# Experts in slots of 128 rows, two resident sets of weights, outputs added in DRAM

## The edit

A slot has 128 rows, and there are 39 of them. In the hidden products the rows are stationary and 512 columns of weights stream; the hidden activations are turned by 16 transposes a slot. Each expert's weights are loaded once, in the order of the experts, into the half of one buffer that the expert before last has left; TensorE reads from a table which half a slot uses and which expert it waits for, and the streamed operand's address contains that value. VectorE alone cuts the weights of experts 1 to 7. The product of gate and up and its low part are made by GpSimd. A slot row carries two values more, the token's number and its weight, which makes it 2,064 bytes; therefore the scatter runs in two rounds of 16. ScalarE weighs a slot's output, and GpSimd adds it to a DRAM array, `token_sums`, with an indirect transfer that accumulates, one after the other. That array was set to the tokens' values before; at the end it is copied to the output. The routing tables grow to 40 slots. Rows of a slot that no token fills add to rows behind the last token.

The diff, cut to its core (lines that are removed stand in the listing above):

```diff
-SLOT = 256
+SLOT = 128
+ROW = 2 * D + 4
...
+        XS = nc.dram_tensor("slot_rows", [NSLOT * SLOT, ROW // 2], I32)
...
+        ACC = nc.dram_tensor("token_sums", [NT * P + P, D], F32)
...
+        WBIG = R12[:, :].bitcast(F16)
+        EVEN, ODD = 32768, 0
+        ZT = [R1[:, 12288 + 512 * n:12800 + 512 * n].bitcast(F16) for n in range(2)]
+        zin = [R1[:, 13312 + 516 * n:13312 + 516 * n + ROW // 2] for n in range(2)]
+        SIDX = R1[:, 14400:14440].bitcast(I32)
+        SWT = R1[:, 14440:14480]
...
+            at = (ODD if e % 2 else EVEN) + (c % 4) * 6 * CH + (c // 4) * 2 * CH
+            return WBIG[:, at:at + CH], WBIG[:, at + CH:at + 2 * CH]
...
+            for k in range(2):
+                if k:
+                    pool.wait_ge(scattered, NT * 16)
+                nc.gpsimd.tensor_copy(tags[:, 1], wts[:, k, :]).then_inc(tagged, 1)
+                pool.wait_ge(tagged, k + 1)
+                for t in range(NT):
...
+                        in_=ZHL[:, t * ROW:(t + 1) * ROW].bitcast(I32), in_offset=None).then_inc(scattered, 16)
...
+        def sp_x3(sp):
+            sp.wait_ge(wc_used, NT)
+            for b in range(NB):
+                sp.dma_start(ACC[b * S:(b + 1) * S, :].rearrange("(t p) d -> p t d", p=P),
+                             X[:, b * TPB * D:(b + 1) * TPB * D].rearrange("p (t d) -> p t d", t=TPB)).then_inc(x3_out, 16)
+        def sp_experts(sp):
+            sp.wait_ge(lg_ps, 2)
+            for e in range(NE):
+                for c in range(NCH):
+                    n = e * NCH + c
+                    if n >= RING:
+                        sp.wait_ge(cut_lo, n - RING + 1)
+                    r = c % RING
+                    if c < 8:
+                        sp.dma_start(raw[r], (w0 if c < 4 else w1)[e, (c % 4) * P:(c % 4 + 1) * P, :]).then_inc(wraw_in[r], 16)
+                    else:
+                        sp.dma_start(raw[r].rearrange("p (c m) -> p c m", c=2),
+                                     wo[e, (c % 4) * 2 * P:(c % 4 + 1) * 2 * P, :].rearrange(
+                                         "(c p) m -> p c m", p=P)).then_inc(wraw_in[r], 16)
...
+        PARTS = ((0, 0), (0, 1), (1, 0))
         def pe_slots(pe):
+            def weights(place, at):
+                return WBIG[:, bass.ds(place + at, 512)]
...
+            def hidden(s, n, half, place, steps):
+                for i in steps:
+                    g, k, (pw, pz) = i // 12, i % 12 // 3, PARTS[i % 3]
+                    if i % 12 == 0 and beyond(s, 0):
+                        pe.wait_ge(u_sb if g else sl_sb, s * 2 + half - 1)
+                    at = k * 6 * CH + g * 2 * CH + pw * CH + half * 512
+                    mm = nc.tensor.matmul(bank[2 * half + g], ZT[n][:, (4 * pz + k) * P:(4 * pz + k + 1) * P],
+                                          weights(place, at), start=(i % 12 == 0), stop=(i % 12 == 11))
+                    if i % 12 == 11:
+                        mm.then_inc(h_ps, 1)
+            def turn(s, half):
+                pe.wait_ge(il_sb, s * 2 + half + 1)
+                if beyond(s, 0):
+                    pe.wait_ge(itt_sb, s * 2 + half - 1)
+                for c in range(8):
+                    src = (IL if c // 4 else IH)[half]
+                    mm = nc.tensor.transpose(bank[6 + half].bitcast(F16)[:, c * P:(c + 1) * P],
+                                             src[:, c % 4 * P:(c % 4 + 1) * P], ident_h[:])
+                mm.then_inc(it_turned, 1)
+            def down(s, half, place):
+                pe.wait_ge(itt_sb, s * 2 + half + 1)
+                if half == 0 and beyond(s, 0):
+                    pe.wait_ge(y_sb, s)
+                for i in range(12):
+                    c, (pw, pz) = half * 4 + i // 3, PARTS[i % 3]
+                    at = (c // 2) * 6 * CH + 4 * CH + pw * CH + (c % 2) * D
+                    mm = nc.tensor.matmul(bank[4], ITT[half][:, (4 * pz + c % 4) * P:(4 * pz + c % 4 + 1) * P],
+                                          weights(place, at), start=(half == 0 and i == 0), stop=(half == 1 and i == 11))
+                mm.then_inc(d_ps, 1)
+            def slot(s, n, expert, place, before, last):
+                pe.wait_ge(slz_act, s + 1)
+                pe.wait_ge(cut_lo, expert * NCH + 8)
+                hidden(s, n, 0, place, range(0, 16))
+                if before is not None:
+                    turn(s - 1, 1)
+                hidden(s, n, 0, place, range(16, 24))
+                if before is not None:
+                    down(s - 1, 1, before)
+                hidden(s, n, 1, place, range(0, 16))
+                turn(s, 0)
+                hidden(s, n, 1, place, range(16, 24))
                 if not last:
                     zturn(s + 1, 1 - n)
+                pe.wait_ge(cut_lo, expert * NCH + 12)
+                down(s, 0, place)
...
+            def place_of(s):
+                return pe.value_load(slot_place[0:1, bass.ds(s, 1)], min_val=0, max_val=EVEN)
...
+            with pe.Fori(3, NSLOT - 4, 2) as s:
+                before, place = place_of(s - 1), place_of(s)
+                slot(s, 1, expert_of(s), place, before, False)
+                after = place_of(s + 1)
+                slot(s + 1, 0, expert_of(s + 1), after, place, False)
...
+            def first_cut(c):
+                chunk_landed(act, 0, c)
+                nc.scalar.activation(chunk_place(0, c)[0], raw[c % RING], ACT.Copy, scale=WSCALE).then_inc(cut_hi, 1)
+            def rows(s, n):
+                act.dma_start(zin[n].bitcast(I32), XS[bass.ds(s * SLOT, SLOT), :]).then_inc(zin_in[n], 16)
+            def zcopy(s, n, more):
                 act.wait_ge(slz_ps, s + 1)
+                nc.scalar.copy(ZT[n], bank[5].bitcast(F16)).then_inc(slz_act, 1)
+                if more:
+                    act.wait_ge(tagged, s * 2 + 4)
+                    rows(s + 2, n)
+            def gate(s, half):
+                act.wait_ge(h_ps, s * 4 + 2 * half + 1)
+                if beyond(s, 0):
+                    act.wait_ge(it32, s * 2 + half - 1)
+                nc.scalar.activation(SL[half], bank[2 * half], ACT.Silu, scale=1.0 / WSCALE).then_inc(sl_sb, 1)
+            def up(s, half):
+                act.wait_ge(h_ps, s * 4 + 2 * half + 2)
+                nc.scalar.activation(U[half], bank[2 * half + 1], ACT.Copy, scale=1.0 / WSCALE).then_inc(u_sb, 1)
+            def high(s, half):
+                act.wait_ge(it32, s * 2 + half + 1)
+                if beyond(s, 0):
+                    act.wait_ge(it_turned, s * 2 + half - 1)
+                nc.scalar.copy(IH[half], IT[half]).then_inc(ih_sb, 1)
+            def turned(s, half):
+                act.wait_ge(it_turned, s * 2 + half + 1)
+                if beyond(s, 0):
+                    act.wait_ge(d_ps, s * 2 + half - 1)
+                nc.scalar.copy(ITT[half], bank[6 + half].bitcast(F16)).then_inc(itt_sb, 1)
...
+            def weigh(s, n):
+                act.wait_ge(d_ps, s * 2 + 2)
+                act.wait_ge(tagged, s * 2 + 4)
                 if beyond(s, 1):
+                    act.wait_ge(added, (s - 1) * 16)
+                nc.scalar.activation(ysb[n], bank[4], ACT.Copy, scale=SWT[:, bass.ds(s, 1)]).then_inc(y_sb, 1)
+            def slot(s, n, first, last, more):
+                gate(s, 0)
+                if not first:
+                    turned(s - 1, 1)
+                up(s, 0)
+                high(s, 0)
+                if not first:
+                    weigh(s - 1, 1 - n)
+                gate(s, 1)
+                turned(s, 0)
+                up(s, 1)
+                if not last:
+                    zcopy(s + 1, 1 - n, more)
+                high(s, 1)
...
+        def dve_experts(v):
+            def high(e, c):
+                chunk_landed(v, e, c)
+                nc.vector.tensor_scalar(chunk_place(e, c)[0], raw[c % RING], WSCALE, None, ALU.mult).then_inc(cut_hi, 1)
+            def low(e, c):
+                hi, lo = chunk_place(e, c)
+                chunk_landed(v, e, c)
+                v.wait_ge(cut_hi, e * NCH + c + 1)
+                nc.vector.scalar_tensor_tensor(out=lo, in0=raw[c % RING], scalar=WSCALE, in1=hi, op0=ALU.mult,
+                                               op1=ALU.subtract).then_inc(cut_lo, 1)
+            for c in range(NCH):
+                low(0, c)
+            v.wait_ge(scattered, 2 * NT * 16)
+            for e in range(1, NE):
+                if e > 1:
+                    slots = v.value_load(slots_upto[0:1, e - 2:e - 1], min_val=1, max_val=NSLOT)
+                    v.wait_ge(d_ps, slots * 2)
+                high(e, 0)
+                for c in range(1, NCH):
+                    high(e, c)
+                    low(e, c - 1)
+                low(e, NCH - 1)
...
+        def pool_slots(pool):
+            def tag(s):
+                z = zin[s % 2]
+                pool.wait_ge(zin_in[s % 2], s // 2 * 16 + 16)
+                nc.gpsimd.tensor_copy(SIDX[:, s:s + 1], z[:, D:D + 1]).then_inc(tagged, 1)
```

(163 more changed lines are left out.)

210 lines of the change are left out of this document (44 added, 166 removed).

## What the kernel has to compute

```
gate_logits = einsum('bsd,de->bse', x, gate_kernel)
top_k_weights, top_k_indices = top_k(gate_logits, 2)
combine = softmax(top_k_weights) spread over the 8 experts
h0 = einsum('bsd,edm->bsem', x, w0_kernel)      # w0, w1: 8 x 512 x 1024
h1 = einsum('bsd,edm->bsem', x, w1_kernel)
inter = silu(h0) * h1
out = einsum('bse,bsem,emd->bsd', combine, inter, wo_kernel)   # wo: 8 x 1024 x 512
x = x + tanh(g_ffn[1]) * out
```

## The kernel as it stood

| what | value |
|---|---|
| median of three runs | 2,026.69 us |
| the profiled execution, its own time | 2,025.98 us |
| its span in the trace | 2,024.2 us |
| PE busy | 1,630.6 us, 81% |
| DVE busy | 1,423.6 us, 70% |
| ACT busy | 1,094.4 us, 54% |
| POOL busy | 370.4 us, 18% |
| chain that ended last, by engine | PE 61%, DVE 24%, issue 8%, DMA 3%, POOL 2%, ACT 1% |

### Its profile

The page is one execution under the profiler, slowest core; times in us unless marked ns, Lnnn a source line. Parts: engine busy times, 40 slices in busy tenths (PEclk is TensorE's granted clock), DMA queues, the critical chain, the costliest instruction groups (busy, mean ns, idle before and its releaser), DMA issues.

```text
span 2024.2 us, 34941 instructions
## 1 busy us (share of the span) xinstructions
PE 1630.6 (81%) x12711; PEld 1063.6 (53%) x12790; DVE 1423.6 (70%) x2198; ACT 1094.4 (54%) x1591; POOL 370.4 (18%) x313
## 2 busy tenths in 40 slices
PE   6666666767676759999998808999999999999980
PEld 3454444523333324444443706777777777777760
DVE  3999997978888877777774534666666666666634
ACT  5899999332222236766764324555555555555520
POOL 3000000200000007777776070000000000000005
PEclk9777777878888869999999558999999999999995
DMA  9311100000000000000000076766766676676707
GB/s 354 116 42 42 43 1 27 1 0 0 0 0 0 0 0 2 2 2 2 2 2 1 1 284 219 236 230 225 235 222 237 212 237 223 229 237 220 237 31 238
DMA packets 86621, 222.41 MB, mean 110 GB/s; under 512 B 7552, under 2 KB 7808, under 8 KB 86016
## 3 DMA queue, kind: packets, MB, share of 16 engines
q1 hardware_dynamic: 80880, 204.37, 29.7%
q0 software_dynamic: 5120, 16.78, 2.5%
q10 hardware_dynamic: 528, 0.02, 0.0%
HBM read 184.44 MB, written 36.70 MB: 109 GB/s over the span
## 4 chain that ended last, share of the span: by engine, by line
PE 61%; DVE 24%; issue 8%; DMA 3%; POOL 2%; ACT 1%; DVEq 0%; SPq 0%; POOLq 0%; ACTq 0%
PE PS L1638 24%; PE PS L1657 12%; PE PS L1218 3%; PE PS L1228 3%; PE PS L858 3%; PE PS L1203 3%; PE PS L1217 2%; PE PS L1258 2%; DMA wring<-in_L_ffn_w_gate_dram 2%; DVE R L776 2%; DVE R L761 2%; DVE R L486 2%; DVE R L771 2%; POOL R L1807 2%; DVE R L794 1%
## 5 line engine op out<-in xcount | busy, mean ns | idle before, releaser
L1638 PE MATMUL PS<-R 128*128 128x256 f16 x4416 | 498.7, 273 | 1.1 <-ACT R L1694 1.1
L1638 PEld LDWEIGHTS PS<-R 128*128 128x128 f16 x4416 | 431.9, 98 | 66.3 <-issue 1.4
L413 ACT ACTIVATE R<-R 128x512 bf16<-128x512 f32 x448 | 277.8, 709 | 14.3 <-DVE R L518 6.8
L1657 PE MATMUL PS<-R 128*128 128x512 f16 x1104 | 253.3, 379 | 0.2 <-DVE R L1767 0.2
L1345 DVE SCALAR_TENSOR_TENSOR R<-wring,R 128x1024 f16<-128x1024 f32 x184 | 221.2, 1222 | 27.0 <-ACT R L1340 23.7
L433 PE MATMUL PS<-R,ident_b 128*128 128x256 bf16 (+1 forms) x1056 | 165.5, 316 | 79.4 <-ACT R L413 74.8
L1013 DVE TENSOR_REDUCE R<-PS 128x1 f32<-128x512 f32 x256 | 167.7, 685 | 78.2 <-PE PS L1203 76.7
L858 PE MATMUL PS<-R 128*128 128x512 bf16 x495 | 142.4, 437 | 78.6 <-DVE R L794 58.9
L1340 ACT ACTIVATE R<-wring 128x1024 f16<-128x1024 f32 x184 | 188.9, 1050 | 23.2 <-DMA wring<-in_L_ffn_w_kernel_dram 20.9
L1135 ACT ACTIVATE R<-PS 128x512 f32<-128x512 f32 x256 | 150.9, 597 | 87.4 <-PE PS L1218 86.4
L1759 DVE SCALAR_TENSOR_TENSOR R<-PS,R 128x512 f32<-128x512 f32 x92 | 63.5, 690 | 165.1 <-ACT R L1707 165.1
(11 more groups left out here) (245 smaller groups left out, 2382.9 us busy)
## 6 DMA issues: line engine op xcount, KB each, us to landing
wring<-in_L_ffn_w_kernel_dram SPq DMA_DIRECT2D x138, 512.0 KB, 4.5
R<-in_L_ffn_w_kernel_dram SPq DMA_DIRECT2D x46, 512.0 KB, 4.8
wring<-in_L_ffn_wo_kernel_dram SPq DMA_DIRECT2D x46, 512.0 KB, 5.2
R<-in_L_ffn_wo_kernel_dram SPq DMA_DIRECT2D x46, 512.0 KB, 5.2
slot_rows<-R SPq DMA_DIRECT2D x1, 11776.0 KB, 41.5
R<-slot_rows SPq DMA_DIRECT2D x23, 512.0 KB, 4.3
slot_out<-R SPq DMA_DIRECT2D x23, 512.0 KB, 3.1
X<-in_x_dram SPq DMA_DIRECT2D x4, 1024.0 KB, 8.8
```

The costliest lines, as they stand in the source:

```text
L413: nc.scalar.activation(marks[:, j * S:(j + 1) * S], SIM[:, tile * S:(tile + 1) * S], ACT.Sign, bias=cfloat[:, tile:tile + 1], scale=-1.0). ...
L1638: mm = nc.tensor.matmul(bank[2 * (j % 2) + m][:, g * SLOT:(g + 1) * SLOT], w[:, at:at + P], z[:, pz * 1024 + k * SLOT:pz * 1024 + (k + 1) ...
L1657: mm = nc.tensor.matmul(bank[6 + t], src[:, c * SLOT + t * P:c * SLOT + (t + 1) * P], w[:, at:at + D], start=(c == 0 and src is IH and pw ...
```

## A guess before measuring

TensorE was taken to bound the expert stage. From 2,026.7 us: slots -80, register loads +35, GpSimd spill-over +8, end -25, scatter in two rounds +3, giving 1,968 us, range 1,920 to 2,030.

## On the chip

Run time went down by 4.6%.

The kernel after takes 1,934.15 us, median of four runs (1,928.86 to 1,937.03), against 2,027.68 us, median of four (2,024.45 to 2,029.75), for the kernel before: ratio 0.9536, 95% interval 0.9516 to 0.9556, 93.5 us less. The profiled execution's span is 1,931.2 us.

What follows compares the result with a forecast made beforehand.

Steps and rivals of the forecast that it cites:

- the 35 us set down for the loads into TensorE's registers: Expert stage: two or three loads of the resident set's offset per slot cost 0.9 us a slot, 35 us in all.
- A slot was predicted at 17.0 us: Expert stage: 72 products take 15.6 us, 24 transposes 1.4 us; 39 slots cost 662 us, 80 us under the 742 us.
- the 1.0 us of SyncE: On SyncE, about 1.0 us between the slot table's write ending and the first transfer needing a load; basis for 0.9 us a slot.
- GpSimd's work: Turning hidden activations in the slots: about 4.4 us a half under 6 us of products, spilling over by 8 us during weight splits.
- The end was predicted at 34 us: After the products: transposed half 5 us, accumulating transfer 7 us, 4 MB copy about 22 us; 25 less than the 58.7 us before.
- The scatter in two rounds: Before the expert stage: scattering in two rounds costs about 3 us.
- all three terms: Expert stage: 39 slots at 662 us, register loads 35 us, and GpSimd's spill-over 8 us.
- The strongest way to the other side: Sequencer needs 0.25 us per register-formed address, loads on top: slot 20 us, kernel near 2,060 us; slower overall given 0.12.

## Looking back

### Why the prediction came out on the right side, and too high

Predicted were 1,968 us (1,920 to 2,030), measured 1,934.15 us. The direction and the main terms held; the 35 us set down for the loads into TensorE's registers did not.

The main cause of the gain is twofold. First, fewer padded rows go through TensorE, the engine that bounds the kernel: 39 slots of 128 are 4,992 rows, 23 of 256 are 5,888, for 4,096 pairs of token and expert. The slots went from 742.3 to 686.1 us, 56.3 us. The kernel before, cut from 23 to 21 slots (5,376 rows) and otherwise the same, fell from 2,026.12 to 1,960.2 us. Second, the end: from the last product to the end of the span 21.8 us instead of 58.7 us, since GpSimd no longer issues 32 gathers one after the other; with the gathers put back at the end of the changed kernel it took 42.1 us more.

The resident weights alone bring nothing. The kernel before with loads and cuts of 8 columns instead of 1,024 took 2,025.73 us against 2,026.12 us. That they are what makes small slots possible is argued and not shown. By my estimate from the traces, a slot of 16.9 us that loaded its own 6 MB would need about 370 GB/s, where the slots of before moved about 230 GB/s (the most in any stretch of 10 us around the scatter was 420 GB/s), and VectorE's 12 low parts of 1.22 us would fill 14.6 us of it. No run had small slots without them.

Point by point:

- A slot was predicted at 17.0 us from 0.216 us for 512 columns and 24 transposes in 1.4 us, 39 of them at 662 us, 80 us less. Right: a slot without a stop took 16.89 us. By the pace of before, 32.3 us for 256 rows, 896 rows fewer would be 113 us; the new order pays some of it back in transposes. With one transpose for eight a slot took 15.71 us, so 21 transposes cost 1.18 us and all 24 about 1.35 us, 53 us over 39 slots, where the 23 slots of before spent about 22 us on theirs. Of the 82 us that remain, some 21 us go into stops, which the next points tell (about 10 us at the turns of the loop and 11.1 us in waits for GpSimd), and about 4 us more are not assigned.
- The loads of the slot table into TensorE's registers were predicted at 0.9 us a slot, 35 us. This step failed. A turn of the loop, with two slots and five loads, is only 0.64 us longer than two slots without them, 10 us in 16 turns, and with the whole schedule written into the program, without loop and loads, the slots took 7.0 us less. I had taken the 1.0 us of SyncE, a delay from a value to its first use, for lost time on TensorE. The loads do take their time, about 0.7 us each on the sequencer, but they take it while TensorE works on products that were issued before, and that overlap is what I had left out. The one stop in two slots stands at the start of a turn, where branch and three loads together last 2.5 us, as long as the 12 products ahead; behind the loop's end the same three loads, with a shorter branch and fixed places in the table, cause no stop. No run varied the branch or the number of loads by itself.
- GpSimd's work was predicted to spill over by 8 us while VectorE splits weights. The sum was about right (TensorE waited 9.7 us for GpSimd up to the last half slot), but by luck, for the way was not a spill of about a microsecond in many slots. It was one stop of 7.87 us in the first slot, where the product took 8.60 us. With the cuts of expert 1 put off until the first slot was done it took 1.26 us, and the slots took 7.9 us less. In the later bursts the product took up to 2.1 us, and from 1,300 to 1,850 us TensorE waited for GpSimd 1.8 us in all.
- The end was predicted at 34 us from the last slot's work on, 25 us less. The half slot that is transposed at the very end came near to the 5 us expected (6.0 us from the end of the products before to that of the last ones). The accumulating transfer with its weighing took 6.0 us instead of 7, and the copy from DRAM to DRAM 15.8 us instead of 22: 28 us in all, and so 31 us less instead of 25.
- The scatter in two rounds was predicted at 3 us. From the cast of the positions to the first product it took 59.9 us instead of 55.3 us, 4.6 us more. In the profiled execution the stages before happened to end 4.4 us earlier, and the start of the slots stood still. In the four changed forms of the kernel after, which scatter in the same way, the slots began at 1,225.5 to 1,227.1 us, so the 3 us were about right and that one execution hides them.

So of the miss of 34 us, 25 us lie in the slots before the last half one (705 us predicted with all three terms, 680 us measured), 6 us at the end and 3 us in front of the slots. In the slots it is the register loads, 35 us predicted and 7 to 10 us measured. The strongest way to the other side, a sequencer that needs 0.25 us for a product whose address is in a register, did not come about: 16 such products took 3.62 us, as with fixed addresses.

### What to carry to other kernels

Where one engine is busy all the time, count what it is given, filled and padded, and look for the form that gives it less; resources that others save (here 104 of 222 MB of transfers and a fifth of VectorE's busy time) are worth only what they make possible for it. A delay from issue to use measured on an idle queue is no cost on a full one: read what the queue has ahead of it. A row of small transfers that one engine issues after everything else costs its issue time, and adding as one goes, under the products, takes it off the end.

### What the runs showed of the hardware

GpSimd can be kept out for as long as VectorE has a row of instructions ready. This is the end of the row in the kernel after (timeline):

```profile
1232.00 8.60 POOL L1798 TENSOR_TENSOR R<-R 128x512 f32<-128x512 f32 x1 [9.24 <-ACT R L1706]
...
1236.53 0.69 DVE L1762 TENSOR_SCALAR R<-R 128x1024 f16<-128x1024 f32 x1
1237.13 2.35 DVE L1768 SCALAR_TENSOR_TENSOR R<-R 128x1024 f16<-128x1024 f32 x2
1240.64 0.62 ACT L1712 CAST R<-R 128x512 f16<-128x512 f32 x1 [8.78 <-POOL R L1798]
```

VectorE's row of cuts ends at 1,239.48 us and GpSimd's product at 1,240.60 us, 1.1 us later, which is about the product's own time. In four kernels that kept this order the product ended 1.1 us behind the row, whenever it had begun (it took 8.3 to 10.2 us), and with the row put off until the first slot was done it took 1.26 us. In a later row of the same kind the two took turns (timeline of the kernel after, around 1,333 us):

```profile
1332.72 1.63 POOL L1798 TENSOR_TENSOR R<-R 128x512 f32<-128x512 f32 x1 [2.29 <-issue]
1333.14 1.75 DVE L1762 TENSOR_SCALAR R<-R 128x1024 f16<-128x1024 f32 x1
```

Here the product takes 1.63 us, and the cut behind it 1.75 us instead of 0.69 us. The Trainium skill, "SBUF — State Buffer", section "Who interferes with whom", says that VectorE and GpSimd share a pair of ports as an exclusive lock: when a VectorE instruction uses both port pairs, whoever issues first has the shared pair for the whole instruction and the other fully blocks. It also says that a VectorE instruction with two inputs in SBUF, as the low part of a cut is, contends with one of GpSimd that reads SBUF. The turns agree with it, with 1.63 and 1.75 us. As I read that rule, the product in the first slot would have waited for one instruction of VectorE; the measurement says that it ended only behind all of them. What makes the first row different from the later ones, the runs do not show.

After its stop in the first slot TensorE's eight transposes took 1.03 us, later 0.61 us, and the granted clock from 1,240 to 1,260 us was 0.86: part of that stretch ran at 1.2 instead of 2.4 GHz. One load of a table's value into a register takes 0.30 us on TensorE's sequencer, and the next one follows after about 0.7 us. Two more numbers: an accumulating transfer of 128 rows of 2 KB takes 1.6 us on GpSimd, where a gather takes 0.95 us, and lands in about 4.9 us; spread under the products, 38 of the 39 cost the kernel nothing that the trace shows.
